# Selective state-space block: mixer, middle norm and feed-forward network as one stage

## What was changed

One function, `phase_main`, takes the place of `phase_mixer` and `phase_norm_ffn`, with one set of SBUF buffers (`whi`, `wlo`, `wost`, `wohi`, `wolo`, `sg`, `ys`; the FFN's `y` is the mixer's `dec`) and one set of eight PSUM banks for both. The first block's sums of squares (`square_sums(0)`), root, `old`, `residual` and statistics move into the mixer's iterations 124 to 127, its `scaled` into iteration 128, its first two `back` into iteration 129; `old(4)` and `old(5)` move into iteration 128. From unit 124 on the hidden projection uses one bank, `ph[0]`, for every unit, with a wait for the unit ahead of it. The loads and splits of the FFN's first weights move into the mixer's last iterations. The order of work inside the FFN's units is as before.

```diff
-def phase_mixer(nc, d, g):
+def phase_main(nc, d, g, out):
...
+        fy = dec
+        pu = trY[:, 0, :]
+        turn = lambda n: ph[1 if n < CP or n % 2 == 0 else 0]
+        pt = lambda n: (trY[:, 1, :] if n % 2 == 0 else y[:]).rearrange("p (c t) -> p c t", c=KE)
+        pv = [ph[1][:, 0:2 * CP].rearrange("p (t n) -> p t n", n=2), pu[:, 0:2 * (TT - CP)].rearrange("p (t n) -> p t n", n=2)]
+        NORM_AT = UNITS - 4
...
+        def input_bank(k):
+            return ph[k % 2 if k < NORM_AT else 0]
...
         @block.sync
...
+                if k == UNITS - 6:
...
+                    sp.dma_start(wst[:, 0:2 * E], d["w_ffn"][0]).then_inc(f["w"], 16)
...
+                    sp.dma_start(wost[:], d["w_down"][0].rearrange("m p n -> p m n")).then_inc(f["wo"], 16)
...
         @block.scalar
...
+                if k == NORM_AT + 1:
+                    take_rms(0, FIRST_TB)
+                if k == UNITS:
+                    take_root(mid, 0)
+                    for n in range(CP):
+                        scaled(mid, n, "n")
...
+                if k == NORM_AT:
+                    f_split_w(0)
...
             new(0)
-            scaled(mid, 2, "n")
+            f_split_w(1)
             new(1)
-            scaled(mid, 3, "n")
-            split_w(1)
+            take_rms(1, OTHER_TBS)
             new(2)
             new(3)
...
         @block.vector
...
+                if k == NORM_AT + 1:
+                    rms_scale(0, FIRST_TB)
+                if k == UNITS:
+                    norm_scales(mid, 0)
...
+                if k in (NORM_AT + 2, NORM_AT + 3):
+                    residual(1 if k == NORM_AT + 2 else 3)
...
+                if k == NORM_AT:
+                    mean_square(0, FIRST_TB)
+                if k in (NORM_AT + 1, NORM_AT + 2):
+                    residual(0 if k == NORM_AT + 1 else 2)
+                if k == NORM_AT + 3:
+                    variance(mid, 0)
+            low(0)
+            mean_square(1, OTHER_TBS)
+            low(1)
+            rms_scale(1, OTHER_TBS)
+            residual(4)
+            low(2)
+            residual(5)
+            low(3)
+            residual(6)
+            residual(7)
             variance(mid, 1)
-            scales(mid, 1)
+            norm_scales(mid, 1)
...
         @block.tensor
...
+            def old(n):
...
+                wait(pe, f["x"], n if n < CP else n - 1)
...
+                if n >= CP:
+                    pe.wait_ge(s["conv"], 3 * UNITS)
...
+            def back(n):
+                pe.wait_ge(f["n"], n + 1)
+                wait(pe, f["lo"], n - 1)
+                pe.wait_ge(s["sq"], UNITS - (n + 1) % 2)
+                pe.wait_ge(s["y"], 3 * UNITS - (n + 1) % 2)
...
+            def square_sums(part, tiles):
+                pe.wait_ge(f["one"], 1)
+                pe.wait_ge(s["sqa"], UNITS - 3 * PAIR // 4 if part == 0 else UNITS)
...
-                    wait(pe, s["conv"], 3 * k - 3)
-                    project(k, 0, ph[k % 2][:]).then_inc(s["Ah"], 1)
+                    wait(pe, s["conv"], 3 * k if k > NORM_AT else 3 * k - 3)
+                    project(k, 0, input_bank(k)[:]).then_inc(s["Ah"], 1)
...
+                if k in (NORM_AT + 2, NORM_AT + 3):
+                    old(1 if k == NORM_AT + 2 else 3)
+                if k == UNITS:
+                    old(4)
+                    old(5)
...
+                    if k == NORM_AT + 1:
+                        old(0)
...
+                if k == NORM_AT + 2:
+                    old(2)
...
+                if k == NORM_AT:
+                    square_sums(0, range(CP))
+                if k == UNITS + 1:
+                    back(0)
+                    back(1)
+            pe.wait_ge(s["y"], 3 * UNITS - 1)
+            square_sums(1, range(CP, TT))
+            back(2)
+            back(3)
+            old(6)
+            old(7)
...
-        phase_mixer(nc, d, g)
-        phase_norm_ffn(nc, d, g, out)
+        phase_main(nc, d, g, out)
```

More of the change, by code:

```diff
@@ L657, in _, with inverse_root @@
                 mm.then_inc(s_G, 1)
-def phase_mixer(nc, d, g):
+def inverse_root(eng, after, out, var, root, inv):
+    after(eng.reciprocal(inv, root))
+    after(eng.tensor_tensor(inv, inv, var, ALU.mult))
+    after(eng.tensor_tensor(inv, inv, root, ALU.add))
+    after(eng.tensor_scalar(inv, inv, 0.5, None, ALU.mult))
+    after(eng.reciprocal(out, inv))
+def phase_main(nc, d, g, out):
     with ExitStack() as ctx:
@@ L712, in phase_mixer, with norm @@
             "po", "acc")}
-        block = ctx.enter_context(nc.Block())
+        F_PAIRS = NM // 2
+        fy = dec
+        ones = sb("nm_ones", [P, 2])
+        identr = sb("nm_ident", [P, P], F32R)
+        rvar, rroot, rinv, rrs = [sb("nm_r" + n, [P, TT]) for n in ("var", "root", "inv", "rs")]
+        class Norm:
+            pass
+        def norm(name):
+            x = Norm()
+            x.var, x.root, x.inv, x.rs, x.mrs = [sb(name + n, [P, TT]) for n in ("var", "root", "inv", "rs", "mrs")]
+            x.st = sb(name + "st", [P, TT, 6])
+            x.mv = sb(name + "mv", [P, TT, 2])
+            x.s_st, x.s_mv, x.s_var, x.s_root, x.s_rs = [sem(name + n) for n in ("st_s", "mv_s", "var_s", "root_s", "rs_s")]
+            return x
+        mid, last = norm("nm_"), norm("o_")
+        pu = trY[:, 0, :]
+        turn = lambda n: ph[1 if n < CP or n % 2 == 0 else 0]
+        pt = lambda n: (trY[:, 1, :] if n % 2 == 0 else y[:]).rearrange("p (c t) -> p c t", c=KE)
+        pv = [ph[1][:, 0:2 * CP].rearrange("p (t n) -> p t n", n=2), pu[:, 0:2 * (TT - CP)].rearrange("p (t n) -> p t n", n=2)]
+        FIRST_TB = slice(0, CP)
+        OTHER_TBS = slice(CP, TT)
+        NORM_AT = UNITS - 4
+        f = {n: sem("nf_" + n) for n in (
+            "one", "pv", "rms", "rroot", "rrs",
+            "identr", "H", "x", "n", "B", "hi", "lo", "c",
+            "w", "wo", "whi", "wlo", "wohi", "wolo",
+            "Ag", "Au", "sg", "y", "yhi", "ylo",
+            "po", "acc", "n_act", "n_dve", "out")}
+        block = ctx.enter_context(nc.Block())
+        at_tile = lambda x, n: x[:, :, P * n:P * n + P]
+        tiles_of = lambda tb: range(CP * tb, CP * tb + CP)
+        at_of = lambda tb: slice(CP * tb, CP * tb + CP)
+        ON_VECTOR = (TT - 2, TT - 1)
+        WINDOWS = NT - 1
         flat = lambda x: x.rearrange("p c h -> p (c h)")
@@ L737, in split_at, with f_unit, f_there, f_products @@
             return NJ
+        def f_unit(k):
+            return k // PAIR * 2 + k % 2, k % PAIR // 2
+        def f_there(k):
+            return 0 <= k < FUNITS
+        def f_products(k):
+            odd, first = (k - 2, 2) if k % 2 else (k - 1, 0)
+            if not f_there(odd):
+                return []
+            return [(odd, CP * (odd // 2) + m, CP * f_unit(odd)[1] + m, m) for m in (first, first + 1)]
+        def f_split_at(k):
+            if k % PAIR == 3 and k // PAIR + 1 < F_PAIRS:
+                return k // PAIR * 2 + 2
+            if k % PAIR == PAIR - 1 and k // PAIR + 1 < F_PAIRS:
+                return k // PAIR * 2 + 3
+            return NM
+        def complete(k):
+            tb = (k - (FUNITS - PAIR + 3)) // 2
+            return tb if k % 2 and 0 <= tb < NT else None
         @block.sync
@@ L834, in _ @@
                     nc.scalar.activation(ys[0][:, v % 4], y[:], ACT.Copy).then_inc(s["yhi"], 1)
[L836 to L930, removed]
-                    split_w(1)
-                if there(k) and split_at(k) < NJ:
-                    split_w(split_at(k))
@@ L1286, in _, with accumulate @@
             ts = nc.vector.tensor_scalar
+            dve.wait_ge(s["whi"], 1)
+            tt(wlo[:, 0], wst[:, 0:2 * E], whi[:, 0].bitcast(F32), ALU.subtract).then_inc(s["wlo"], 1)
+            dve.wait_ge(s["eye"], 16)
+            nc.vector.tensor_copy(one[:, 1:, :], one[:, 0:1, :].to_broadcast([P, 2 * CP - 1, CHUNK])).then_inc(s["init"], 1)
+            dve.wait_ge(s["init"], 1)
+            def accumulate(odd, at, n, m):
+                dve.wait_ge(s["po"], at + 1)
+                wait(dve, s["acc"], at - 15)
+                tt(g.acc[:, n, :], g.acc[:, n, :], po[m % 2][:], ALU.add).then_inc(s["acc"], 1)
             chain = [0]
@@ L1323, in multiply @@
[L1323 to L1334 removed]
+                dve.wait_ge(f["Au"], k + 1)
@@ new lines, in multiply @@
+                dve.wait_ge(f["sg"], k + 1)
+                dve.wait_ge(s["Z"], UNITS)
+                wait(dve, f["yhi"], k - 1)
+                wait(dve, f["ylo"], k - 1)
+                tt(fy[:, k % 2], sg[:, k % 2], pu, ALU.mult).then_inc(f["y"], 1)
+            def low_y(k):
+                dve.wait_ge(f["yhi"], k + 1)
+                wait(dve, f["po"], CP * ((k - 4) // 2 + 1))
+                tt(ys[1][:, k % 4], fy[:, k % 2], ys[0][:, k % 4].bitcast(F32), ALU.subtract).then_inc(f["ylo"], 1)
@@ L1336, in final_stats, with f_accumulate @@
+            def f_accumulate(odd, at, n, m):
+                dve.wait_ge(f["po"], at + 1)
```

(245 more changed lines are left out.)

389 lines of the change are left out of this document (81 added, 308 removed).

## The computation

```python
# mixer, per sequence of 256 tokens
gate, h_BC, dt = split(h @ W_in.T)                 # 4096, 4096 + 256, 64 columns
h_BC = silu(causal_conv(h_BC, conv_w, taps=4) + conv_b)
y    = (M @ (hidden * dt)) + D * hidden            # per chunk of 64 tokens, M = (C B^T) * decays
yf   = y * silu(gate)
var  = mean(yf * yf)                               # over all 4096 channels of a token
mix  = (norm_w * yf * rsqrt(var + eps)) @ W_out.T
h = layernorm(h + mix)                             # the middle norm
h = layernorm(h + (silu(h @ w_gate.T) * (h @ w_up.T)) @ w_down.T)
```

## The kernel as it stood

| | before |
|---|---|
| median of 3 runs (lowest to highest) | 2007.88 us (2007.56 to 2008.83) |
| the profiled execution: time, span | 2006.75 us, 2004.9 us |
| PE busy (TensorE matmul) | 1883.9 us, 94% of the span |
| DVE busy (VectorE) | 1371.6 us, 68% |
| ACT busy (ScalarE) | 690.4 us, 34% |
| POOL busy (GpSimd) | 534.0 us, 27% |

### Its profile

The page is one execution under the profiler, slowest core; times in us unless marked ns, Lnnn a source line. Parts: engine busy times, 40 slices in busy tenths (PEclk is TensorE's granted clock), DMA queues, the critical chain, the costliest instruction groups (busy, mean ns, idle before and its releaser), DMA issues. The chain is left out here.

```text
span 2004.9 us, 34147 instructions
## 1 busy us (share of the span) xinstructions
PE 1883.9 (94%) x13044; PEld 1520.7 (76%) x13044; DVE 1371.6 (68%) x2192; ACT 690.4 (34%) x1116; POOL 534.0 (27%) x371
## 2 busy tenths in 40 slices
PE   0677999999999999999999999999889999999998
PEld 0455778887888788878878887887768888888886
DVE  8857888888888888888788888887553333333335
ACT  1755333333333333333333333333342212121114
POOL 5751332333333333332333233332100000000000
PEclk9998999999999999999999999999689999999999
DMA  1512111111111111211111211200100001000102
GB/s 42 138 46 81 52 53 48 50 53 49 51 50 43 60 50 38 66 50 38 60 55 38 60 50 43 61 27 32 33 21 22 22 22 32 21 22 22 32 1 84
DMA packets 52016, 91.08 MB, mean 45 GB/s; under 512 B 15760, under 2 KB 16656, under 8 KB 51728
## 3 DMA queue, kind: packets, MB, share of 16 engines
q1 hardware_dynamic: 51856, 88.90, 14.7%
HBM read 74.72 MB, written 5.77 MB: 40 GB/s over the span
## 5 line engine op out<-in xcount | busy, mean ns | idle before, releaser
L923 POOL TENSOR_TENSOR M<-Z,G 128x512 f32<-128x512 f32 x128 | 164.4, 1285 | 817.6 <-DVE Z L863 817.6
L878 DVE SCALAR_TENSOR_TENSOR cv<-ph,par_j,cv 128x506 f32<-128x506 f32 (+2 forms) x384 | 285.4, 743 | 14.2 <-ACT cv L810 5.1
L1324 DVE TENSOR_TENSOR f_y<-f_sg,f_pu 128x512 f32<-128x512 f32 x64 | 44.0, 687 | 275.7 <-PE f_pu L420 275.7
L420 PE MATMUL pg<-hhi,whi 128*128 128x512 f32 x512 | 212.8, 416 | 0.0
L420 PE MATMUL ph<-hhi,whi 128*128 128x512 f32 x512 | 201.3, 393 | 6.1 <-DVE wlo L841 3.7
L420 PE MATMUL pg<-hhi,wlo 128*128 128x512 f32 x512 | 201.3, 393 | 0.0
L420 PE MATMUL ph<-hhi,wlo 128*128 128x512 f32 x512 | 200.9, 392 | 0.0
L420 PE MATMUL ph<-hlo,whi 128*128 128x512 f32 x512 | 200.4, 391 | 0.0
L420 PE MATMUL pg<-hlo,whi 128*128 128x512 f32 x512 | 199.8, 390 | 0.0
L810 ACT ACTIVATE cv<-ph,par_j 128x512 f32<-128x512 f32 x128 | 99.7, 779 | 255.8 <-PE ph L420 255.8
L828 ACT ACTIVATE hs<-cv 128x512 f32<-128x512 f32 x128 | 80.8, 631 | 281.0 <-DVE cv L878 280.9
(11 more groups left out here) (218 smaller groups left out, 4043.8 us busy)
## 6 DMA issues: line engine op xcount, KB each, us to landing
dec<-decay SPq DMA_DIRECT2D x256, 128.0 KB, 2.9
stage<-in_w_mix SPq DMA_DIRECT2D x32, 516.0 KB, 4.2
Vs<-V SPq DMA_DIRECT2D x64, 128.0 KB, 2.3
wost<-in_w_out SPq DMA_DIRECT2D x16, 512.0 KB, 3.9
stage<-in_w_ffn SPq DMA_DIRECT2D x16, 512.0 KB, 3.5
f_wost<-in_w_down SPq DMA_DIRECT2D x8, 512.0 KB, 3.7
out<-acc SPq DMA_DIRECT2D x3, 1024.0 KB, 4.3
x<-in_x SPq DMA_DIRECT2D x1, 1024.0 KB, 4.9
```

The lines of the kernel that those rows point to most:

```text
L420: mm = nc.tensor.matmul(out, w_of(w, k), h_of(h, k), start=(k == 0 and n == 0), stop=(k == KE - 1 and n == 2))
L878: stt(cv[:, :, late:], projected[:, :, 0:H - late], par[:, j % 4, tap:tap + 1], cv[:, :, late:], ALU.mult, ALU.add).then_inc(s["conv"], 1)
L923: tt(M[:], Z[:], g.G[:, CP * tb:CP * tb + CP, :].unsqueeze(1).to_broadcast([P, 2, CP, CHUNK]), ALU.mult).then_inc(s["M"], 1)
```

## Expected

TensorE was taken to bound the mixer, latency the handover to the FFN; 18.6 us saved against 6.5 given back made a gain of about 12 to 13, plus up to 2.7: 1994.5 us, range 1988 to 2002.

## Measured

The kernel needs nearly the same time, 0.44% less.

| | before | after |
|---|---|---|
| median (lowest to highest) | 2007.75 us (2007.56 to 2008.83) | 1999.27 us (1997.80 to 1999.78) |
| ratio, 95% interval | | 0.9956 (0.9944 to 0.9968) |
| profiled execution: time, span | 2006.75 us, 2004.9 us | 1999.53 us, 1997.7 us |
| start of the last unit's transposes in the mixer | 1399.18 us | 1403.91 us |
| end of the mixer's last output product | 1414.9 us | 1420.9 us |

What follows compares the result with a forecast made beforehand.

Steps and rivals of the forecast that it cites:

- a handover bound by latency: Mixer's last output product to FFN's first gate projection: 26.6 us, each tile passing from TensorE to VectorE and ScalarE and back.
- The savings of 18.6 us: Handover: stage break 1.2 us, early sums of squares 1.0, first block's norm work 11.4, half the transposes-and-splits stretch 5.0.
- 6.5 given back: Mixer's end and handover: four old tiles 3.5 us, early sums 0.5, second root about 1.5, transposes among output products about 1.
- the second root: In the handover: formerly beside the old matmuls, now exposed, costing about 1.5 us.
- Four tiles of `old` and the early sums at 4.0 us: In the full mixer's last units: four tiles of old cost 3.5 us, the early sums of squares 0.5.
- kept TensorE from nothing in these units: Mixer's last units: VectorE has nearly 4 us in 20 free, enough for one residual per unit.
- the single bank: Hidden projection in the mixer's last units: using a single bank should cost nothing.
- the strongest way to slower: Last four mixer units: insertions stall TensorE, its clock halves, 38 us lost against 18.6 saved, about 2027 us; slower 0.05.
- The 3.25 us wait for M: At the mixer's end: this wait takes in old of tiles 4 and 5 for nothing.
- A first gate projection at full clock: FFN's start: the first gate projection, 5.38 us at half clock, gains up to 2.7 us more at full clock.
- Inside the FFN's units I expect nothing new.: FFN's units: no change expected from the merged stages; no size given.

## Afterwards

### Why the prediction was right, and where it was not

**Main cause.** The kernel is faster because the first block's norm has left the handover between mixer and FFN. The FFN's first gate projection starts at 1429.9 us instead of 1441.4, 11.5 us earlier. With the stages merged but the norm left behind the mixer it started at 1439.7 and the kernel took 2006.8 us, no different from the kernel before (ratio 1.000, 0.999 to 1.0009). So 9.75 of the 11.5 us are the norm's move, the other 1.8 the merging with the early loads of the FFN's first weights. The merging by itself gained nothing in the end, since it also made the FFN slower by 3.7 us (493.4 us from the seventh unit to the end with the norm left behind, 489.6 before). Of the 11.5 us of the whole change, 0.6 went in the FFN's first six units (73.9 us before, 74.5 after) and 3.7 in the rest of the FFN: net 7.2 us of span. The medians differ by 8.5, since the profiled execution of the kernel before lies 1.0 us below its median and that of the kernel after 0.3 above.

**The range and the direction.** The forecast was 1994.5 us, 1988 to 2002; measured 1999.3, a ratio of 0.9956 (0.9944 to 0.9968), so faster, by less than half a per cent. The mechanism was the one named: a handover bound by latency gets shorter when the norm moves into the mixer. Of the gain, 13.4 us were forecast and 8.5 came (7.2 by the spans). By the spans 6.2 us are missing: 3.7 in the FFN's later units, 1.9 in its first six (1.3 forecast as gained, 0.6 lost), and 0.6 in the mixer's end and the handover.

**The savings of 18.6 us against 6.5 given back.** 1.5 of the 6.5, the second root, lie in the handover, so the forecast was a handover shorter by 17.1 us and a mixer that ends 5.0 later. From the last output product to the first gate projection 26.6 us became 9.0, a saving of 17.6 (the root and what hangs on it took 1.85, from the last sum of squares to the first residual); the mixer's end came 6.1 us later. Their difference is 11.5, forecast 12.1. That the mixer's end was missed by only 1.1 us is partly luck: waits of 1.5 us that the sum did not have stand against 1.0 us that it did not have either, as less of the last output products ran at half clock.

**Four tiles of `old` and the early sums at 4.0 us.** Measured about 4.4; the last transposes came 4.7 later, 0.3 of it from before these units. TensorE was busy 20.00 of 20 us there, so the last units took the insertions at the price of their own time and no more. VectorE went from 16.2 to 18.5 us busy of 20 and kept TensorE from nothing in these units, and the single bank cost nothing, both as forecast. The fall to half clock in those units, the strongest way to slower, did not happen: the clock there stayed at 1.00.

**The 3.25 us wait for M, said to take in two tiles of `old` for nothing.** Only in part. From the last transposes to the chunk products there were 3.85 us before and 4.44 after, because `M` itself came later: VectorE worked on the norm's variance ahead of the operation that feeds `M`. A further 0.9 us went on a wait for ScalarE, which scales four tiles of the norm (to 1413.0 us) ahead of the copy of `y` that the output product needs. ScalarE got the factors for this late. Two VectorE products of four numbers a partition, on the way to the factors, took 0.66 and 1.20 us where each took 0.17 at its next use, and each ended 0.02 us after a GpSimd operation. That is 1.5 us, more than the 0.9 waited; that the wait would go without it is argued, no run tried it.

**A first gate projection at full clock, up to 2.7 us more.** Seven of its twelve matmuls did run at full clock, and it ended after 4.0 us instead of 5.4, but nothing came of it. The next piece of TensorE waited for the second block's norm (1.15 us idle, ended by ScalarE at 1435.1); from the first gate projection to the second there are 11.2 us, before 10.9.

**The step that failed: "Inside the FFN's units I expect nothing new."** The prediction put this term at nothing and gave no ground for it. The units went from 8.16 us to 8.27 and 8.18, and from the seventh unit to the end 489.6 us became 493.3. These 3.7 us are the largest part of what is missing from the gain. The cause is the place of the shared buffers in SBUF. The mixer's set has a table of 128 bytes a partition ahead of the output weights `wohi1` and `wolo1` and of `ys`, but behind `w2hi` and `w2lo`; the FFN's old set had none. With only the two small tables moved behind `ys` the units were back at 8.16 us and the kernel took 1992.6 us (ratio to before 0.9932, 0.9915 to 0.9948); in another order of buffers with units of 8.16 us, putting only the 128-byte table in front brought 8.27 and 8.18 back, and 1994.0 us became 1999.5 (one run each). The units are the surer measure, as the third FFN unit moves these times by 1.6 us for another reason. The first explanation tried, four more waits per unit in TensorE's stream, was wrong: without them the time stayed (1999.1 us), and added to the kernel before they left its units at 8.16. The mixer had paid the same tax all along: its units were 9.54 us in every other pair of channel tiles, and 9.51 in all once the table was moved. From its unit 8 to its unit 120 it took 1067.0 us before and after the change, and 1064.7 us with the small tables moved, 2.2 us less.

**What stays open.** The change as a whole shares PSUM banks too, but with the small tables moved the FFN is as fast as ever in the shared banks, so they cost nothing there. Why 128 bytes slow the matmuls, no run shows. The kernel before was not run with its small tables moved, so how much it would gain without the merging is open; its mixer has the same 2.2 us to win. The third FFN unit moves by 1.6 us between kernels, as its up projection falls into a stretch at half clock (4.34 us) or not (2.76 us); what decides it is open.

### What to carry to other kernels

Work that bounds a handover between stages by latency is cheap inside a stage that one engine fills: it costs that engine at least its own busy time (here 4.4 us, and 6.1 at the mixer's end with the waits there) and takes the round trips out of the handover (here 17.6 us). When buffers of two stages are merged, compare the busy times of steady units, not only the waits: an engine without a gap can still have become slower. Try small tables behind the large buffers that TensorE reads (padding them was not tried here), and look at the mean duration of one matmul before and after.

### What the runs showed of the hardware

At full clock a matmul of 512 columns that streamed `w2hi` took 389 ns or 396 ns on average, and the twelve of an output product followed one another every 226.7 ns (2.72 us) or 233 ns (2.80 us), depending on 128 bytes of a buffer's place. With the weights' buffer `ys` shifted and the moving operand `w2hi` not, it was slow; with both shifted (`wohi1` and `ys`) or neither, it was fast but for the first few at a change of buffers (8.18 us a unit instead of 8.16). That the relative offset of the two operands is what matters fits every kernel of this study, but no run shifted `ys` alone.

Waits on semaphores that had long been reached cost TensorE's stream nothing that shows: four more to each 36 matmuls left the unit at 8.16 us.

Two products of VectorE on four numbers a partition took 0.66 and 1.20 us instead of 0.17 while GpSimd multiplied and added tiles, and each ended 0.02 us after a GpSimd operation. This stood in all five kernels with the norm's statistics in the mixer, and with the norm behind the mixer, where GpSimd did nothing beside them, each took 0.17. So a short VectorE operation can wait out a GpSimd operation of 1.3 us.

The Trainium skill, "TensorE: Matmul & The Clock Gate", section "Step-by-step: what each phase is for", states that TensorE has two independent read ports to SBUF and that loading the next tile's weights takes no read bandwidth from the running matmul. The loads kept their 188 ns in these traces and were hidden behind matmuls in both cases, but the matmul beside them was 7 ns longer at one placing of the buffers than at the other, so here the two did not run wholly without effect on each other, or the place alone slowed the matmul; the runs do not tell these apart.
